# Router matmuls of two token tiles interleaved with the base matmuls of another tile

## What was changed

`router(6)`, `router(7)` and `base(2)` are replaced by one function. It waits first for what `base(2)` waited for, then for what the two routers waited for, and issues the 12 base matmuls with the 16 router matmuls between them. The number and the shapes of the matmuls stay. The signal `r_mm` for a tile goes out behind its last matmul, in the last chunk.

```diff
+            def base_and_routers(t, routers):
+
+                if t >= 2:
+                    pe.wait_ge(normed, t - 1)
+                for r in routers:
+                    pe.wait_ge(x_lo, r + 1)
+                    pe.wait_ge(r_part, r - 1)
+                for c in range(C):
+                    for k, (a, b) in enumerate(((xT_hi, WT_hi), (xT_hi, WT_lo), (xT_lo, WT_hi))):
+                        nc.tensor.matmul(bank_y[t % 2][:], lhsT=a[:, t, c, :], rhs=b[:, c, :], start=c == 0 and k == 0, stop=False)
+                        for j, r in enumerate(routers):
+                            if k == j:
+                                nc.tensor.matmul(bank_z[r % 2][:, 0:2 * RT], lhsT=xT_hi[:, r, c, :],
+                                                 rhs=RT_w[:, c, :, :].rearrange("p k n -> p (k n)"), start=c == 0, stop=False)
+                            if k == j + 1:
+                                last = nc.tensor.matmul(bank_z[r % 2][:, 0:RT], lhsT=xT_lo[:, r, c, :], rhs=RT_hi[:, c, :],
+                                                        start=False, stop=c == C - 1)
+                                if c == C - 1:
+                                    last.then_inc(r_mm, 1)
...
             router(5)
             transpose_weight(0, 0)
             transpose_weight(0, 1)
-            router(6)
-            router(7)
-            base(2)
+            base_and_routers(2, (6, 7))
             lora(2)
             base(3)
```

## What the kernel has to compute

```python
base = jnp.einsum('btd,od->bto', x, W)
logits = jnp.einsum('btd,ed->bte', x, Wr) + bias      # bias: 5.0 at the tile's own expert
topw, topi = jax.lax.top_k(logits, 2)
weights = jax.nn.softmax(topw, axis=-1)
gates = jnp.sum(jax.nn.one_hot(topi, E) * weights[..., None], axis=-2)
h = jnp.einsum('btd,erd->bter', x, A)
y = base + 2.0 * jnp.einsum('bter,bte,eor->bto', h, gates, B)
h = _layernorm(y, gamma, beta)
h = _dyn_quant_linear(h, w1, b1)      # per-row int8 fake-quant of h and w1
h = gelu(h, approximate=False)
h = _dyn_quant_linear(h, w3, b3)
return x + h
```

## Baseline

| what | value |
|---|---|
| time, median of 3 (lowest to highest) | 85.58 us (85.58 to 86.65) |
| span of the profiled execution, first to last instruction | 83.4 us |
| time of the profiled execution beside that span | not listed apart from the three times |
| PE busy | 67.0 us (80%) |
| DVE busy | 68.1 us (82%) |
| ACT busy | 51.9 us (62%) |
| POOL busy | 44.7 us (54%) |
| chain that ended last, by engine | DVE 44%, SPq 19%, issue 11%, POOL 10%, DMA 9% |
| DVE busy from 34.8 to 41.0 us | 5.90 of 6.20 us |
| DVE busy from 41 to 60 us | 18.21 of 19.00 us |
| PE busy from 41 to 60 us | 18.66 of 19.00 us |
| DVE busy from 60 to 83 us | 20.67 of 23.00 us |
| granted TensorE clock, 24 to 60 us | 1.00 |

### Its profile

One profiled execution on the slowest core, in us unless ns is written; L12 is line 12 of the kernel. 1 busy time (PEld: TensorE's weight loads), 2 busy tenths in 40 slices (PEclk: granted clock), 3 DMA queues, 4 the chain that ended last, 5 costly groups with the idle time before them and its releaser, 6 DMA issues.

```text
span 83.4 us, 1389 instructions
## 1 busy us (share of the span) xinstructions
PE 67.0 (80%) x412; PEld 48.9 (59%) x416; DVE 68.1 (82%) x175; ACT 51.9 (62%) x90; POOL 44.7 (54%) x64
## 2 busy tenths in 40 slices
PE   0069999999597999998798999999999996454600
PEld 0068899888495998876584766764864432111400
DVE  1014939999729988999988999999999999999980
ACT  4105577173279399589996248769758997656200
POOL 3000041305999689964999760871783899910000
PEclk9999999999999999999999999999999999999975
DMA  0699999999994050060000000000003002072342
GB/s 7 154 352 408 393 349 93 237 212 284 247 383 171 5 121 4 1 121 13 0 0 4 0 0 0 0 0 0 4 8 126 0 21 109 0 277 100 126 166 86
DMA packets 9799, 9.55 MB, mean 115 GB/s; under 512 B 5176, under 2 KB 5432, under 8 KB 9792
## 3 DMA queue, kind: packets, MB, share of 16 engines
q1 hardware_dynamic: 9648, 9.46, 37.6%
q10 hardware_dynamic: 144, 0.00, 0.1%
HBM read 7.36 MB, written 2.10 MB: 113 GB/s over the span
## 4 chain that ended last, share of the span: by engine, by line
DVE 44%; SPq 19%; issue 11%; POOL 10%; DMA 9%; ACT 2%; PE 1%; DVEq 0%; POOLq 0%
DVE amax L688 9%; DMA wq_sb<-in_L_ffn_w 9%; SPq L234 7%; DVE ln L735 5%; DVE stats L709 5%; SPq L217 4%; POOL pre L299 3%; POOL rstd L288 3%; DVE z1s L749 3%; SPq L221 2%; DVE w_amax L635 2%; SPq L229 2%; DVE pre L588 2%; POOL hg L328 2%; DVE bank_z L749 2%
## 5 line engine op out<-in xcount | busy, mean ns | idle before, releaser
L933 PE MATMUL bank_y<-WT_hi,xT_hi 128*128 128x512 f32 x32 | 13.4, 420 | 0.0
L933 PE MATMUL bank_y<-WT_hi,xT_lo 128*128 128x512 f32 x32 | 12.5, 392 | 0.0
L933 PE MATMUL bank_y<-WT_lo,xT_hi 128*128 128x512 f32 x32 | 12.5, 391 | 0.0
L277 POOL TENSOR_TENSOR x_sb<-x_sb,b_b 128x512 f32<-128x512 f32 x8 | 10.3, 1308 | 4.0 <-DMA b_b<-in_L_ffn_b 4.0
L467 ACT ACTIVATE qT<-bank_q 128x512 bf16<-128x512 int16 x16 | 9.4, 594 | 2.8 <-PE bank_q L1024 2.8
L1044 PE MATMUL bank_z<-wqT,qT 128*128 128x512 bf16 x37 | 9.5, 380 | 1.5 <-ACT qT L467 1.4
L321 POOL TENSOR_TENSOR lh<-h_part 128x136 f32<-128x136 f32 x8 | 3.8, 483 | 12.4 <-ACT h_part L404 12.4
L927 PE MATMUL bank_t<-ident,x_sb 128*128 128x128 f32 x32 | 5.6, 317 | 5.0 <-DMA x_sb<-in_x 5.0
L396 ACT CAST xT_hi<-bank_t 128x512 fp32r<-128x512 f32 x8 | 4.5, 589 | 7.0 <-PE bank_t L927 7.0
L945 PE MATMUL bank_z<-RT_w,xT_hi 128*128 128x272 f32 x32 | 8.3, 339 | 0.1
L1024 PEld LDWEIGHTS bank_q<-ident,q_mg 128*128 128x128 bf16 x64 | 3.9, 98 | 7.3 <-ACT q_mg L458 4.8
(11 more groups left out here) (103 smaller groups left out, 176.5 us busy)
## 6 DMA issues: line engine op xcount, KB each, us to landing
x_sb<-in_x SPq DMA_DIRECT2D x8, 256.0 KB, 5.1
wq_sb<-in_L_ffn_w SPq DMA_DIRECT2D x8, 256.0 KB, 6.4
out<-o_sb SPq DMA_DIRECT2D x7, 256.0 KB, 2.0
W_sb<-in_L_cond_W SPq DMA_DIRECT2D x4, 256.0 KB, 5.2
b_b<-in_L_ffn_b SPq DMA_DIRECT2D x2, 256.0 KB, 5.8
w_row<-w_steps SPq DMA_DIRECT2D x2, 256.0 KB, 4.0
A_sb<-in_L_cond_A SPq DMA_DIRECT2D x1, 256.0 KB, 4.3
B_sb<-in_L_cond_B SPq DMA_DIRECT2D x4, 64.0 KB, 6.0
```

What stands on the lines that cost most here:

```text
L277: nc.gpsimd.tensor_tensor(x_sb[:, t, :], x_sb[:, t, :], b3_b[:], ALU.add).then_inc(xb_done, 1)
L933: last = nc.tensor.matmul(dst, lhsT=left[a], rhs=right[b], start=start and k == 0, stop=stop and k == 2)
```

## Timing with the edit

The kernel now needs 3.3% more time.

| kernel | median, us | lowest to highest | ratio to before (95% interval) |
|---|---|---|---|
| before | 86.06 | 85.58 to 86.65 | |
| changed | 88.81 | 88.08 to 89.08 | 1.033 (1.028 to 1.038) |

The change makes the kernel 2.75 us slower. Both medians are of four executions; the 85.58 us given for the kernel before is the median of its first three. The profiled execution took 88.08 us, its span is 86.3 us.

A forecast was written before the change was run, and what follows sets the result against it. The prediction took TensorE as busy throughout where the change acts and VectorE as almost without idle time from about 34 us. It summed 85.58 + 3.2 - 0.4 = 88.4 us, range 87.0 to 89.5.

The forecast's parts named there:

- The old order filled a wait: TensorE before base(2): routers fill the wait for normalise(0)'s bank; the new order idles about 1.35 us, delaying lora(2) 1.3 us.
- TensorE's own delay: lora(2) and base(3) come 1.3 us later on TensorE; the forecast sum adds nothing for this.
- the strongest rival: VectorE slack and lighter contention absorb most, denser matmuls save 0.5 us: about 86.3 us; within 2% had chance 0.10.
- The block takes the same time, or some tenths less: TensorE's interleaved routers and base(2): 4.74 us as before, or some tenths less; end near 35.2 us instead of 33.87.
- denser packing: In TensorE's interleaved block, short router matmuls might hide weight loads behind 512 columns, saving some tenths of a us.
- The router results come late, and VectorE loses 3.2 us: Last router sum ends near 36.3 us instead of 33.05; sort_logits(1) waits for it, costing VectorE about 3.2 us.
- The logits collide with the addition of beta again: sort_logits(1)'s first operation, 1.22 us before, again runs beside GpSimd's beta addition, as both move with the sums.
- ScalarE's queue shifts: ScalarE's router copies block weight rounding behind them: a shift of about 3 us less its 1.24 us idle time.
- A delay of VectorE is hardly made up: VectorE has almost no idle time from about 34 us: busy 5.90 of 6.20 us, then 18.21 of 19.00.
- Small waits give 0.3 to 0.6 us back: Small waits later on return 0.3 to 0.6 us of the loss, taken as 0.4 us in the sum.

The follow-up runs named there:

- second run: The changed kernel itself, unaltered, measured again on the same chip as the kernel with the base product first: 89.38 us against 85.98 for before, ratio 1.045.

## Looking back

### Why the prediction was right

Places in the traces are told here from normalise(0), the VectorE operation that frees the bank which base(2) writes. "The logits" are the first operation of VectorE's sorting, which waits for the router sums of tiles 4 to 7.

**The main cause.** The changed kernel is slower (88.81 against 86.06 us, ratio 1.033, interval 1.028 to 1.038) because the router results of tiles 6 and 7 come about 3.3 us later, and VectorE, ScalarE and GpSimd all have a consumer of them in the middle of their in-order queues. VectorE idles 3.21 us in front of the logits, and the delay is still 3.28 us at the normalisation of the last tile. With TensorE as interleaved and as late as in the changed kernel, but these three queues not held (the logits of tiles 4 to 7 taken from the sums of tiles 0 to 3, the ScalarE copies and the GpSimd sums moved behind other work), the kernel took 86.21 us against 86.28 for before, and the delay at the last normalisation was 0.03 us.

**The old order filled a wait: right.** The prediction said that nothing of the merged block could start before normalise(0) had freed its bank, so TensorE would idle about 1.35 us and reach lora(2) 1.3 us late. The row shows 1.17 us of listed idle time, and lora(2) came at 5.53 instead of 4.16 us, 1.37 us later.

**TensorE's own delay is no term of the sum: right.** The prediction added nothing for it, and told the way on which it alone reaches the end (about 86.3 us) as the strongest rival. With the same wait placed in front but the routers still first, TensorE was just as late and the kernel took 86.43 against 86.28 us, ratio 1.002 with an interval up to 1.007. There normalise(7) came 0.55 us later, of which 0.49 us was already there at the logits; in that kernel and in the changed one VectorE waits for TensorE nowhere up to normalise(7). Where VectorE was held by nothing else, TensorE's delay showed as a wait of 0.85 us, which cheaper sorting and two smaller waits took up.

**The block takes the same time, or some tenths less: the same it was.** The 28 matmuls took 4.74 us in both kernels, and 4.70 us with the base product ahead of the routers and nothing interleaved. One chunk costs 1.16 us interleaved (32.25 - 31.09 from base matmul to base matmul) and nearly the same in pieces: three base matmuls at 2.81 / 12 us and two router pairs at 1.93 / 8 us make 0.70 + 0.48 us. In the changed kernel a 136-column matmul takes 0.06 us to the next start, and the matmul behind it 0.05 us more than otherwise: 0.28 instead of 0.23 us with 512 columns, 0.17 instead of 0.12 us with 272. Between the routers of the kernel before the two router matmuls start 0.06 and 0.17 us apart as well. The Trainium skill, TensorE: Matmul & The Clock Gate, section Back-to-back issue gap, says that the spacing is set by the weight load and the matmul together. The traces agree in so far as columns alone don't set it: a pair of 408 columns with two loads costs 0.24 us and a single matmul of 512 columns 0.23. That denser packing could hide more of the loads is refuted for this order.

**The router results come late, and VectorE loses 3.2 us: right.** The logits began at 6.70 instead of 3.43 us: 3.27. Interleaving stretches the routers over the whole base product, so both tiles finish with it. The last router matmul came 4.18 us later (5.47 instead of 1.29 us), but the last sum only 3.33 us (it ended at 6.67 instead of 3.34), because before GpSimd was still busy with another addition when the copies were done. Putting the base product in front without interleaving gave a wait of 3.16 us and 88.97 us against 85.98. It is the position of the last router matmul that costs, not the weaving.

**The logits collide with the addition of beta again: right.** Their first operation took 1.27 us and ended at 35.76 + 1.27 = 37.03 us, when the GpSimd addition that started at 35.69 had ended (36.98). With GpSimd idle, because the logits no longer waited, the same operation took 0.18 us. The Trainium skill, SBUF — State Buffer, section SBUF: two separate sides, says of the port pair that VectorE and GpSimd share that whichever starts first holds it for its whole instruction, where a VectorE operation with two SBUF inputs meets a GpSimd operation that reads SBUF, as here; these three figures agree.

**ScalarE's queue shifts: right in direction, too small in size.** The prediction put the shift at 3 us less 1.24 us of idle time and left it out of the sum. The copies came 4.17 us later (5.26 instead of 1.09 us), and the weight rounding behind them ended 4.13 us later. It cost nothing on top of VectorE's wait, which is as long, but it is a second hold: with VectorE's wait alone taken away the kernel still took 88.06 against 86.28 us, as VectorE then waited 2.58 us for GpSimd and 0.97 us for ScalarE, and 1.95 of the 3.28 us of delay remained. With ScalarE alone set free it was 89.5 us, with the whole delay of 3.28 us. So releasing either of these two by itself leaves most of the loss or all of it; GpSimd alone was not tried.

**A delay of VectorE is hardly made up: right. Small waits give 0.3 to 0.6 us back: wrong.** This is the term that failed, 0.4 us in the sum. The delay was 3.27 us at the logits and 3.28 us at normalise(7). VectorE's remaining waits (0.28 us for rstd, 0.39 us for act) are the same in both kernels: they are round trips through another engine that VectorE itself starts, so they move with it and don't shrink. The trace alone gives 3.3 us, and the last stretch took 86.3 - 68.22 = 18.1 instead of 83.4 - 65.59 = 17.8 us; the comparison of medians gives 2.75 us and the interval 2.4 to 3.3 us. That the forecast loss of 2.8 us lies so near the measured 2.75 us is partly luck: four comparisons with a delay of 3.2 to 3.3 us at normalise(7) gave 2.75, 2.99, 3.22 and 3.40 us, and the forecast got there with a term that the traces don't show.

### What to carry to other kernels

A matmul that runs ahead of a blocked one is filling a wait; before interleaving it with the blocked one, look at what the blocked one waits for, and at who stands idle for the result of the one that is moved back. A late result costs most where its consumers sit in the middle of in-order queues: count every queue that it holds. Here releasing ScalarE alone gave back nothing of a delay of 3.28 us, releasing VectorE alone 1.33 us, and releasing all three queues all of it. A wait that an engine starts itself, through another engine and back, is no slack for a delay of that engine; it can be slack for a delay that arrives in between, as when VectorE's wait for TensorE of 0.85 us shrank its two next waits by 0.50 us.

### What the runs showed of the hardware beyond the expected

The last stretch, behind normalise(7), took between 17.8 and 18.8 us in kernels with the same work there, and the longer ones are those with more slices at the lower granted clock. These are the clock rows of the pages of before, the changed kernel in its second run, and the kernel with the base product first:

```profile
PEclk9999999999999999999999999999999999999975
```

```profile
PEclk9999999999999999999999999999999999999995
```

```profile
PEclk9999999999999999999999999999999999855555
```

From normalise(7) to the end of the span it is 83.4 - 65.59 = 17.8 us, 86.0 - 68.23 = 17.8 us and 87.8 - 69.05 = 18.8 us. A group of four matmuls there, product(1, 6), at the upper level of the clock (2.4 GHz) in the changed kernel run again and at the lower (1.2 GHz) with the base product first:

```profile
78.31 1.04 PE L1064 MATMUL bank_z<-wqT,qT 128*128 128x512 bf16 x4 [0.69 <-ACT qT L467]
```

```profile
79.33 1.89 PE L1044 MATMUL bank_z<-wqT,qT 128*128 128x512 bf16 x4 [0.69 <-ACT qT L467]
```

TensorE was waiting between short groups of matmuls in both, 4.12 and 4.30 us busy of the 6 us from 70 to 76 us at a granted clock of 1.00; the clock fell at different points of the same work. The span of a profile can so differ by about 1 us behind normalise(7) alone. That is why the experiments above are compared at normalise(7) as well as by their times. The kernel with all three queues free ended 84.3 - 65.67 = 18.6 us behind it: its product(1, 6) took 1.88 us, at the same 10.1 us behind normalise(7) as in the kernel before, where it took 1.04 us.
